# First attention's column sums inside its value product, causal value products in joined tiled groups, and another order of steps

### What is the reference?

```python
def layernorm(x, eps=1e-05):
    m = mean(x, axis=-1, keepdims=True)
    v = var(x, axis=-1, keepdims=True)
    return (x - m) / sqrt(v + eps)

h = concatenate([token_mixing(x), txt], axis=1)          # (8, 1101, 64)

# layer 2: attention over xn = layernorm(h); values are xn
q, k = einsum('bnd,ed->bne', xn, Wq), einsum('bnd,ed->bne', xn, Wk)
attn = softmax(einsum('bid,bjd->bij', q, k) * 64 ** -0.5, axis=-1)
h = h + einsum('bij,bjd->bid', attn, xn)

# layer 3: 4 heads of 16, 2 key and value heads, causal
scores = where(tril(ones((T, T))), einsum('bhtd,bhsd->bhts', q, k) / 4, -1e30)
y = einsum('bhts,bhsd->bhtd', softmax(scores, axis=-1), v)
x = x + y @ wo.T
# then 8 experts, the 2 best of which count for each token
```

### What was edited?

- `xv` gets a 65th column of ones. The value product now takes columns 1 to 64, which are channels 1 to 63 and the ones, so the last row of the output is the sum of the exponentials. Channel 0 is left out of the product: the rows of `xv` are normalised and sum to zero, so it is minus the sum of the other 63. `fold_a`, which replaces `fold` in `turn_back`, has 65 columns: the first has minus one in 63 rows of each half and zero in the last, the others are the identity.
- GpSimd's additions, the tile `sums`, the product with `ones` and the semaphore between them go.
- The causal value products of two key tiles are issued as one run: 18 groups of a batch become 10 (chunks of 3, 6 and 9 key tiles become 2, 3 and 5 groups).
- The string of turns is another one, and u, y, v and w start 20, 76, 75 and 61 of their turns late, where it was 37, 77, 79 and 66.

```diff
@@ -100,7 +100,7 @@
         w2_s = sb("w2_s", [P, NG, C])
 
         fold = sb("fold", [P, C])
-        ones = sb("ones", [P, 1])
+        fold_a = sb("fold_a", [P, C + 1])
         w_rows = nc.dram_tensor("w_rows", (B, NE, TP), F32, kind="Internal").ap()
 
 
...
@@ -130,7 +130,6 @@
         sq = norming.take(P, NT, C)
         first = Region(region, 0)
         oT = first.take(P, TP)
-        sums = first.take(P, 2, CW)
         att = first.take(P, 3, C)
         second = Region(region, 2112)
         xc_u = second.take(P, 6, C)
...
@@ -155,7 +154,7 @@
         Y = sb("Y", [P, NT, C])
         st = sb("st", [P, 5, NT])
         st_u = sb("st_u", [P, 5, NT])
-        xv = sb("xv", [P, NT, C])
+        xv = sb("xv", [P, NT, C + 1])
         nmp = sb("nmp", [P, NT, 3])
         nm = sb("nm", [P, NT])
         rden = sb("rden", [P, NT, 1])
...
@@ -354,10 +352,6 @@
 
         PARTS = [Part(0, 0, 6, (0, 1), (0, 1, 2)), Part(1, 6, 9, (2,), (3, 4))]
 
-        def added(n):
-
-            return (NT - 1) * (n // NT) + max(n % NT, 1)
-
         XO, YO = 2, 7
         SIX, IN_TWOS = (0, 1, 3, 4, 5, 6), ((0, 1), (3, 4), (5, 6))
         LENT = {}
...
@@ -558,6 +551,10 @@
                 for h in range(2):
                     parts(dve, w, slice(C * h, C * h + C), stage[:, k, 0:C])
             dve.tensor_tensor(fold[:, :], ident[:, 0:C], ident[:, C:P], ALU.add)
+            for h in range(2):
+                hs = slice(C * h, C * h + C)
+                dve.tensor_copy(fold_a[hs, 1:C + 1], ident[hs, hs])
+                dve.tensor_scalar(fold_a[hs, 0:1], ident[hs, C * h + C - 1:C * h + C], -1.0, None, ALU.add)
             dve.wait_ge(p_set, 4)
             dve.wait_ge(p_pe, 2)
             parts(dve, vo_s, slice(0, C), PS[:, 1, 0:C])
...
@@ -685,6 +682,9 @@
 
                     pool.wait_ge(p_down_T, 2)
                     pool.memset(qp[:, :, :, :, 48:64], 0.0).then_inc(p_slots, 1)
+
+                    pool.wait_ge(p_dv, 3)
+                    pool.memset(xv[:, :, C:C + 1], 1.0).then_inc(p_slots, 1)
                 yield name
 
         def turned3(pe, bank, src, c):
...
@@ -811,11 +811,9 @@
             def turn_back(c):
                 k = xr.next()
                 pe.wait_ge(av_copy, upto(av_copy, c + 1))
-                pe.wait_ge(at_added, upto(at_added, added(NT * (c + 1) - 1)))
                 banks.fill(k, av_rows, upto(av_rows, c + 1))
                 for t in range(3):
-                    pe.matmul(PS[:, k, 66 * t:66 * t + C], oT[:, tile(3 * c + t)], fold[:, :], start=True, stop=True)
-                    m = pe.matmul(PS[:, k, 66 * t + C:66 * t + C + 1], sums[:, c % 2, tile(t)], ones[:, :],
+                    m = pe.matmul(PS[:, k, 66 * t:66 * t + C + 1], oT[:, tile(3 * c + t)], fold_a[:, :],
                                   start=True, stop=True)
                 m.then_inc(av_turned, 1)
 
...
@@ -836,7 +834,7 @@
                         pe.wait_ge(at_exp, upto(at_exp, n - 1))
                         for i in range(0 if jt == 3 else 4, jt + 1):
                             h, key = i % 2, KEYS[i]
-                            pe.matmul(PS[C * h:C * h + C, XO, 0:WIDTH[c]], xv[0:key, i, :],
+                            pe.matmul(PS[C * h:C * h + C, XO, 0:WIDTH[c]], xv[0:key, i, 1:C + 1],
                                       ring_a[0:key, (NT * c + i) % 8, 0:WIDTH[c]], start=(i == h), stop=(i >= NT - 2))\
                                 .then_inc(av_part, 1)
                     if jt == 3 and c >= 1:
...
@@ -949,7 +947,6 @@
                     if n >= 8:
 
                         act.wait_ge(av_part, upto(av_part, n - 7))
-                        act.wait_ge(at_added, upto(at_added, added(n - 8)))
                     key, wide = KEYS[n % NT], WIDTH[n // NT]
                     act.activation(ring_a[0:key, n % 8, 0:wide], PS[0:key, k, 0:wide], ACT.Exp, scale=C ** -0.5)\
                         .then_inc(at_exp, 1)
...
@@ -1271,7 +1268,7 @@
 
         def mix_pool(pool, names, b):
             upto = counts(b)
-            norms = attends = mixes = 0
+            norms = mixes = 0
             for name in names:
                 if name == "mix":
                     n, mixes = mixes, mixes + 1
...
@@ -1281,26 +1278,7 @@
                         pool.wait_ge(moved, upto(moved, n + 1))
                         pool.tensor_tensor(ring[:, n % 6, :], ring[:, n % 6, :], gT[:, n % NTI, half(n // NTI)], ALU.mult)\
                             .then_inc(gated, 1)
-                if name == "attend":
-                    n, attends = attends, attends + 1
-                    c, jt = n // NT, n % NT
-                    if n < 3 * NT and jt:
-
-                        key = KEYS[jt]
-                        pool.wait_ge(at_exp, upto(at_exp, n + 1))
-                        if jt > 1 or c:
-                            pool.wait_ge(at_added, upto(at_added, added(n) - 1))
-                        if jt == 1 and c == 2:
-
-                            pool.wait_ge(av_turned, upto(av_turned, c - 1))
-                        wide = WIDTH[c]
-                        total = sums[0:key, c % 2, 0:wide]
-                        pool.tensor_tensor(total, ring_a[0:key, (n - 1) % 8, 0:wide] if jt == 1 else total,
-                                           ring_a[0:key, n % 8, 0:wide], ALU.add).then_inc(at_added, 1)
-                        if jt == NT - 1:
-
-                            pool.wait_ge(at_added, upto(at_added, added(n)))
-                elif name == "norm":
+                if name == "norm":
                     norms += 1
                     if norms == 5 + 1:
                         root(pool, upto, [st[:, i, :] for i in range(5)], LN_EPS, norm_sum, 0, pool_x, norm_root)
...
@@ -1389,19 +1367,21 @@
                 if u >= 2:
                     v = u - 2
                     c, last, jt = CAUSAL[v]
-                    if last:
-
-                        if jt == 0:
+                    if last and (jt % 2 or jt == 3 * c + 2):
+
+                        keys = (jt - 1, jt) if jt % 2 else (jt,)
+                        if keys[0] == 0:
                             banks.fill(YO, bv_copy, upto(bv_copy, c + 1))
                         pe.wait_ge(bx_exp, upto(bx_exp, v + 1))
                         if jt >= 3 * c:
                             pe.wait_ge(bx_cut, upto(bx_cut, cuts(v // 2 + 1)))
-                        keep, _ = kept(c, jt)
-                        key = KEYS[jt]
-                        for n in range(NH):
-                            pe.matmul(PS[32 * n:32 * n + 32, YO, keep:WIDTH[c]], vv[0:key, jt, n // 2, :],
-                                      ring_y[0:key, 4 * (v // 2 % 3) + n, keep:WIDTH[c]], start=(jt == 0),
-                                      stop=(jt == 3 * c + 2)).then_inc(bv_part, 1)
+                        for j in keys:
+                            keep, _ = kept(c, j)
+                            key, heads = KEYS[j], 4 * ((v // 2 - jt + j) % 3)
+                            for n in range(NH):
+                                pe.matmul(PS[32 * n:32 * n + 32, YO, keep:WIDTH[c]], vv[0:key, j, n // 2, :],
+                                          ring_y[0:key, heads + n, keep:WIDTH[c]], start=(j == 0),
+                                          stop=(j == 3 * c + 2)).then_inc(bv_part, 1)
                     if v - 1 in CAUSAL_END:
                         turn_back(c - 1)
                 yield "causal"
...
@@ -1959,16 +1939,17 @@
 
 
         TURNS_OF_A_BATCH = (
-            "u4 v1 w3 x1 u8 v1 u1 v1 u1 w1 v2 u2 v1 w2 x1 u1 w1 u1 w1 x1 v1 x1 u2 y2 u1 y1 u1 x1 u1 x1 w1 u1 "
-            "w2 y1 x1 u1 x2 w1 u2 x1 u1 x1 u4 x2 u1 w1 u1 w1 x2 y1 u1 y1 u1 y1 u1 y1 x1 y1 x1 y1 x1 w3 y2 w1 "
-            "y1 w2 y2 x1 y3 w1 y2 w1 y2 w1 x2 y1 x1 y3 x1 w1 y2 x2 y1 w1 x1 y2 x3 y6 x1 y1 x2 y1 w2 y1 v1 x4 "
-            "y1 x1 y4 x2 y6 x1 y1 x2 y1 x3 y1 x1 y1 x2 y3 x5 y1 x5 y1 x1 y1 v1 x2 v1 x3 y1 v1 x3 v1 x2 y1 x1 "
-            "v1 x4 v2 x1 v1 y2 x1 y1 x2 y1 v1 y1 v2 x1 y1 x2 v1 y1 v2 x2 v1 x1 v1 y1 v1 x2 v1 x1 v3 x2 v1 x1 "
-            "y1 x1 v1 y1 v6 x1 v3 x2 y1 v2 y1 x3 y1 v1 x3 v1 y1 x1 v1 x1 v4 x2 v7 x1 u1 v1 x3 u1 v2 u1 w1 u3 "
-            "w2 x2 v1 w1 v4 u5 w1 x1 v1 w1 u1 v1 u1 v1 u1 w1 v1 w2 v1 u5 v2 w1 u1 w1 u2 w1 v1"
+            "w1 x2 u1 w1 u1 v2 w1 u2 x1 w1 y2 x1 u1 x1 u1 x1 u1 v1 x1 w1 x2 w1 x1 y1 u1 w1 x1 u2 y1 u1 w1 u5 "
+            "w2 u1 y1 w2 x1 u1 y1 x1 u2 x1 y2 x2 y3 w1 y1 x1 w1 x1 y3 x1 y3 x2 y2 x2 y1 x1 y1 x1 y1 w2 x1 y2 "
+            "w1 y2 x2 y1 x1 w1 y2 x1 y1 x1 y4 w1 y2 w1 x1 y1 x2 y2 w1 y1 w1 y3 x2 y1 x1 y1 x1 y1 x2 y2 x2 y1 "
+            "x1 y1 x2 v1 y1 x3 y2 x1 y1 x4 y1 x1 y1 x1 y1 x2 y2 v1 x2 v1 x2 y1 v1 x2 v1 x3 y1 v1 x1 v1 x1 v1 "
+            "y1 v3 x1 y1 x1 v1 x1 v1 y2 x1 y1 x2 v2 y1 x1 y1 x1 v3 y1 x1 y1 x3 v1 x1 v4 y1 x2 v1 x1 v3 y1 v2 "
+            "x1 y1 v1 x2 v4 y1 v1 x2 v1 x2 v1 y1 x1 v1 x1 v3 x1 v1 x5 v3 x1 v1 x3 v3 x1 v2 x2 u1 x1 u1 x1 u1 "
```

(10 more changed lines are left out.)

### Where does the old version spend its time?

How to read it: one execution, slowest core, us unless ns; L and a number is a source line. 1 busy time by engine, 2 the same in 40 slices (tenths; PEclk the granted TensorE clock), 3 DMA queues, 4 the chain that set the end, 5 groups by cost and what they waited for, 6 DMA issues and landing times.

```text
span 1407.2 us, 23482 instructions
## 1 busy us (share of the span) xinstructions
PE 1289.3 (92%) x8155; PEld 931.9 (66%) x8155; DVE 988.6 (70%) x2103; ACT 724.6 (51%) x1456; POOL 802.9 (57%) x816
## 2 busy tenths in 40 slices
PE   4686899899998999999999999999998999989876
PEld 4464667686776757676766867677676866667554
DVE  2444957896769856897759866798577967699253
ACT  3333365554655465553655456554654646652742
POOL 1634345875287653866277652866458652873245
PEclk9888999999999999999999999999999999999999
DMA  6000000320013100230003200131003200121022
GB/s 176 21 1 8 1 1 1 102 68 21 1 40 95 48 9 1 75 91 17 9 10 107 66 9 1 47 107 29 9 2 91 78 22 2 36 90 49 9 94 87
DMA packets 65389, 60.85 MB, mean 43 GB/s; under 512 B 30457, under 2 KB 64185, under 8 KB 65273
## 3 DMA queue, kind: packets, MB, share of 16 engines
q1 hardware_dynamic: 64120, 55.17, 13.6%
q10 hardware_dynamic: 1152, 4.19, 0.8%
HBM read 56.79 MB, written 2.55 MB: 42 GB/s over the span
## 4 chain that ended last, share of the span: by engine, by line
PE 56%; POOL 18%; DVE 9%; issue 8%; ACT 6%; DMA 2%; SPq 1%; POOLq 0%; ACTq 0%; DVEq 0%
PE PS L698 12%; PE PS L699 10%; POOL region L1298 9%; PE PS L1348 6%; PE PS L1489 5%; POOL ring_y L1951 5%; PE PS L1402 5%; PE PS L1386 5%; PE PS L759 4%; PE PS L693 3%; DVE nmp_y L1638 2%; ACT ring_y L1539 2%; POOL st_u L1269 1%; PE PS L839 1%; DMA ring_y<-w_rows 1%
## 5 line engine op out<-in xcount | busy, mean ns | idle before, releaser
L1951 POOL TENSOR_TENSOR ring_y<-ring_y 128x384 f32<-128x384 f32 (+3 forms) x264 | 275.2, 1060 | 143.2 <-DVE ring_y L1840 116.2
L1539 ACT ACTIVATE ring_y<-PS 128x668 f32<-128x668 f32 (+5 forms) x288 | 182.2, 665 | 92.6 <-PE PS L1386 90.7
L1282 POOL TENSOR_TENSOR ring<-ring,gT 128x512 f32<-128x512 f32 x128 | 163.9, 1302 | 88.3 <-ACT ring L914 88.3
L1604 ACT ACTIVATE ring_y<-PS 128x384 f32<-128x384 f32 (+3 forms) x264 | 123.0, 478 | 175.8 <-PE PS L699 167.5
L698 PE MATMUL PS<-fT,w_s 128*128 128x384 f32 (+2 forms) x528 | 186.4, 354 | 0.4 <-DVE nmp_y L1638 0.2
L1638 DVE TENSOR_REDUCE nmp_y<-PS 128x2 f32<-128x736 f32 (+4 forms) x176 | 167.2, 993 | 27.7 <-PE PS L1348 26.1
L1298 POOL TENSOR_TENSOR region<-region,ring 128x384 f32<-128x384 f32 (+2 forms) x168 | 168.0, 1000 | 22.2 <-POOL region L1298 0.9
L699 PE MATMUL PS<-fT,w_s 128*128 128x384 f32 (+2 forms) x528 | 175.7, 334 | 0.0
L1840 DVE TENSOR_TENSOR ring_y<-PS,ring_y 128x384 f32<-128x384 f32 (+3 forms) x264 | 137.4, 533 | 44.9 <-ACT ring_y L1604 41.1
L1348 PE MATMUL PS<-kT,qT 128*128 128x368 f32 (+5 forms) x480 | 140.3, 379 | 4.6 <-DVE region L1065 1.8
L1489 PE MATMUL PS<-ring_y,w_s 128*64 128x384 f32 (+2 forms) x528 | 109.3, 504 | 33.4 <-POOL ring_y L1951 33.4
(11 more groups left out here) (241 smaller groups left out, 2704.8 us busy)
## 6 DMA issues: line engine op xcount, KB each, us to landing
ring_y<-w_rows SPq DMA_DIRECT2D x48, 192.0 KB
ring_y<-w_rows SPq DMA_DIRECT2D x24, 167.0 KB
ring_y<-w_rows SPq DMA_DIRECT2D x16, 189.0 KB
ring_y<-w_rows SPq DMA_DIRECT2D x16, 186.0 KB
ring_y<-w_rows SPq DMA_DIRECT2D x16, 135.0 KB
ring_y<-w_rows SPq DMA_DIRECT2D x16, 132.0 KB
ring_y<-w_rows SPq DMA_DIRECT2D x16, 129.0 KB
qp<-in_L_tok_d_gamma_batched ACTq DMA_DIRECT2D x4, 512.0 KB, 4.3
```

The costliest lines, as they stand in the source:

```text
L1282: pool.tensor_tensor(ring[:, n % 6, :], ring[:, n % 6, :], gT[:, n % NTI, half(n // NTI)], ALU.mult)\
L1539: act.activation(heads_of(u // 2)[0:key, :, p, keep:WIDTH[c]], PS[0:key, k:k + 2, keep:WIDTH[c]], ACT.Exp, scale=HD ** -0.5).then_inc(bx_e ...
L1951: pool.tensor_tensor(hid[0:gw, u % HIDS, 0:wide], ring_y[0:gw, u % 4, 0:wide], hid[0:gw, u % HIDS, 0:wide], ALU.mult)\
```

### How long did it take before?

| what | before |
|---|---|
| median of 3 runs (lowest to highest) | 1406.84 us (1406.66 to 1409.05) |
| the profiled execution's own time | 1409.9 us |
| its span | 1407.2 us |
| mean granted TensorE clock | 0.978 of full speed |
| TensorE (PE) busy | 1289.3 us, 92% |
| VectorE (DVE) busy | 988.6 us, 70% |
| GpSimd (POOL) busy | 802.9 us, 57% |
| ScalarE (ACT) busy | 724.6 us, 51% |
| GpSimd additions of exponentials (L1298) | 168 with mean 1000 ns, and 24 first ones |
| chain that ended last | PE 56%, POOL 18%, DVE 9%, issue 8%, ACT 6%, DMA 2% |

### What was expected?

TensorE was taken to bound the kernel between fill and drain, so work removed from it is time almost one for one. Savings of 14 + 14 + 10 + 5 = 43 us gave 1364 us, range 1340 to 1388.

### What happened to the run time?

Change in run time: -1.3%.

After the change the kernel takes 1389.85 us (1386.49 to 1390.99), before 1407.94 us in the same comparison: a ratio of 0.9868, with a 95% interval from 0.985 to 0.9885. It is faster by 18.1 us. The profiled execution took 1390.31 us, its span is 1388.6 us, and the mean granted clock 0.981.

A forecast was written before the change was run, and what follows sets the result against it.

The forecast's parts named there:

- Sums: TensorE's separate column-sum products, nine in a batch, 72 in all at 0.20 us, go: 14 us saved.
- Joined groups: Causal value products: 18 groups of a batch become 10, saving 64 fixed parts of 0.22 us, 14 us; earlier scores charged nothing.
- GpSimd freed of 192 additions: GpSimd loses 192 additions of about 1.0 us; of TensorE's 33.4 us wait for expert products, 10 us credited.
- New order: Fill and drain: starting the later sides sooner should shorten both, 5 us credited.
- The rival that the prediction named: All engines' issue order: TensorE waits 6 us more in each of eight batches, 48 us, giving 1427 us; chance of slower 0.07.
- The sum: Whole kernel: savings of 14 + 14 + 10 + 5 = 43 us, so 1364 us.

### Why was the prediction wrong?

The direction was right, the size was not: 43 us were forecast, to 1364 us, and 18.1 us were measured (1389.85 us, ratio 0.9868 from 0.985 to 0.9885). **What made the kernel faster is the column sums taken into the value product, which removes TensorE's own product for them. With this part alone, and the old order, the kernel takes 1393.47 us, a ratio of 0.9883 (0.9865 to 0.9902), 16.5 us below the kernel before. The joined groups and the new order together add nothing that these intervals can tell from zero (0.9868 against 0.9883).** That it was the product and not the freed GpSimd is shown by TensorE's idle time: in the six middle batches it was 31.4 us before and 31.0 us with the sums alone.

1. *Sums: 72 products at 0.20 us, 14 us.* Right, and a little low for a reason it had left out. In the two traces the turn-back and sum products together, from their starts to the next product's and without idle time, take 32.6 us before and 16.0 us after, 16.6 us less. Of these, 14.6 are the products that went; the other 2.0 came from the products that turn back, which got shorter although they grew by a column; no other product stands between them any more. The part alone gained 16.5 us. Its parts match less exactly: the six middle batches got 16.1 us shorter, of which these products are 12.1, and the clock stood at its lower level for 6.8 us there in place of 17.1; in the drain it stood there longer, and the drain took 5.2 us more. A product of one column was worth removing although it streams almost nothing: one with a single column lasted about 0.20 us, one with 65 about 0.23 (0.69 us for three, from 562.10 to 562.79). The Trainium skill states this too, in "TensorEngine Tiling (Array Packing)", section Instruction Overhead: a product with one free column has the same latency as one with 60. The trace comes near that, with 0.20 us for one column and 0.23 for 65.

2. *Joined groups: 64 fixed parts of 0.22 us, 14 us, and nothing charged for the scores that must be there sooner.* This is the step that failed. The fixed part was too large, since the prediction took the full length of a group (0.85 us at 384 columns), whose end the next product overlaps, and not the time to the next product's start (0.78 us). Two single groups took 1.35 us from start to start where one joined group took 1.21, so 0.14 us and about 9 us in all. The larger miss is that the scores were taken to be there in time at no charge. With the old order, joining the groups added 13.2 us to the sums alone. TensorE's idle time in six batches rose from 31.0 to 44.2 us, its wait for GpSimd's mask from 4.1 to 17.1 us in the run. The first tile's products no longer stand between the scores of the second tile and its values; TensorE arrives earlier, while ScalarE's exponentials and the mask of the second tile are still running; in the first group of a batch it waits 1.14 us. Joining only the four masked pairs of a batch gave the whole loss (ratio 0.9992) and a mask wait of 14.5 us; joining only the four unmasked pairs kept that wait at 4.2 us (ratio 0.9927). So the loss sits at the masked pairs, and with all pairs joined the wait for the mask is as large as the loss. That it is the only cause is not shown: with the masked pairs alone it grew by 10.4 us of the 15 lost, and a wait for VectorE before the second attention's projections by 8.8 us. Why the unmasked pairs did not bring their 0.14 us each, but ended about 6 us above the sums alone, is not settled; TensorE then waits 4.7 us at its scores for ScalarE's exponentials, which it didn't before. A later start does not repair it: with joined groups issued one step later the mask wait fell to 5.1 us, but ScalarE then waited 56.8 us for places in its ring, and the kernel took 1414.32 us. The Trainium skill gives joining its reason, in "TensorEngine Tiling (Array Packing)", section Key Properties: a change of the tiling mode drains TensorE. The 0.14 us saved for each pair would fit that, but no run here shows that it is this drain; it is smaller than the wait that joining made.

3. *GpSimd freed of 192 additions: 10 us of TensorE's waits for it.* Wrong under either order. With the old order nothing came: the sums alone leave the wait for GpSimd's expert products (its multiplications for the mixture of experts) at 31.3 us, where it was 33.4. Before the change TensorE waits 1.91 us for them soon after the additions of a batch, but the additions are not what it waits for. In GpSimd's timeline the last of them ends at 582.17 us; then come an expert product, two short steps of a norm, and three more expert products, until TensorE can go on at 589.3 us:

```profile
577.88 4.29 POOL L1298 TENSOR_TENSOR region<-region,ring 128x334 f32<-128x334 f32 x4
582.25 1.22 POOL L1951 TENSOR_TENSOR ring_y<-ring_y 128x384 f32<-128x384 f32 x1
...
585.25 3.92 POOL L1951 TENSOR_TENSOR ring_y<-ring_y 128x384 f32<-128x384 f32 x3
```

With the sums alone GpSimd stands idle for 3.33 us there, and the same three products still come just ahead of a wait of 1.83 us:

```profile
571.07 1.19 POOL L1929 TENSOR_TENSOR ring_y<-ring_y 128x384 f32<-128x384 f32 x1 [3.33 <-DVE ring_y L1818]
...
574.04 3.64 POOL L1929 TENSOR_TENSOR ring_y<-ring_y 128x384 f32<-128x384 f32 x3
```

With the new order the freed time is used: giving GpSimd back additions that nobody reads, in the whole change, raised the time to 1430.05 us, by about 39 us (a ratio of 1.0143 to the kernel before, against 0.9868). The prediction counted waits for GpSimd alone; in this run the wait for the expert products grew by 9.2 us, but VectorE's instructions also became slower while GpSimd added, and TensorE's wait for VectorE's router weights grew from 2.4 to 9.5 us. So the 10 us were no fixed price; the freed time has one under each order.

4. *New order: 5 us, from a shorter fill and drain.* Wrong in its place. The drain after the last value product of the first attention grew from 176.9 to 181.1 us, though the later sides start sooner, and the fill got only 0.7 us shorter. What the order does lies in the middle: the wait for the mask at the first joined group of a batch falls from 1.14 us under the old order to 0.41, and with the sums and the joined groups it is worth about 15 us (ratio 0.9976 with the old order, 0.9868 with the new). But it pays that only for the code it goes with: with the code of before it costs 60 us (1470.42 us), and with the sums but without the joined groups the kernel takes 1416.99 us. So under the new order the sums alone gain 54 us, which is close to the 16.5 us of the products and the 39 us of the freed GpSimd together. The rival that the prediction named, an order that makes TensorE wait 6 us more in each batch and ends at 1427 us, did not come: TensorE's idle time rose from 31.4 to 34.6 us in six batches, by half a microsecond in each.

5. *The sum.* The four terms were added as if each stood by itself. The removed products came through about one for one. The other three depend on one another, and together they gave about 2 us where 29 were forecast: taken one after the other, the freed GpSimd brought nothing, joining the groups cost 13.2 us, and the new order brought about 15 us, part of which is the freed GpSimd's. That the loss of the joined groups was won back was luck as far as the prediction goes: it credited the order with a shorter fill and drain, not with hiding the mask.

### What carries over to other kernels?

Where an engine is busy 97% of the time in a fixed order, count what a change removes from it, and then ask of every regrouped product which work used to run between it and its producer: that work was the lead that hid the producer. Before a wait for an engine is credited, look in that engine's own timeline whether the removed instructions stand directly before the one that releases it, and look whether they slow another engine. An order of steps belongs to the code it was made for, so an order and a code change are measured together and apart.

### What did the runs show of the hardware?

Some of VectorE's instructions took longer while GpSimd added. In the whole change with GpSimd's additions given back, a VectorE product of 128x384 f32 took 1.68 us beside a GpSimd addition; in the whole change alone it took 0.56. A VectorE reduction over as many elements kept its 0.55 us. The 1543 VectorE instructions of six batches took 736.3 us with the additions and 706.5 without; with the old order they took 736.4 us before and 697.0 (one instruction fewer) with the sums alone.

The granted clock differs between executions of the same kernel, and a longer time goes with a lower clock. With only the masked pairs joined, an execution at a mean granted clock of 0.978 took 1404.49 us and one at 0.964 took 1418.9 us. In the profiled execution of the kernel before, the clock stood at its lower level (1.2 instead of 2.4 GHz) for 17.1 us in four stretches of the six middle batches, and after for none; each began within 3 us of the start of TensorE's 1.9 to 2.6 us wait for the expert products, a wait that is 1.1 to 1.2 us long after the change. The wait does not settle it alone, since two others of 1.9 us in the same trace were followed by no lower clock. At half speed 17 us are worth at most 8.5 us, so some of the 22.1 us that the six batches lost may be clock. The sums alone kept their 16.5 us at a mean clock of 0.974, against 0.978 before.
